# The experts' weights of a vision tower: eleven loads, issued in one iteration or one to an iteration

## The chip, the cores and the metric

The kernel runs on one core of one Trainium2 chip. The metric is the device time of one execution in microseconds (us), as the median of several runs. The engines are named as in the profile: PE (TensorE, PEld its weight loads), DVE (VectorE), ACT (ScalarE), POOL (GpSimd) and SP (SyncE, which only issues DMAs here).

## What is computed

A one-layer vision tower over 16 sequences of 256 patches, 512 features wide. A state-space kernel makes the tokens, a class token is put before each sequence (so 257 tokens each), attention follows, and last a layer of experts. Only that last layer matters here:

```python
h = h + _L0_ffn_ref(_layernorm(h, axis=-1), ...)
...
g = flat @ shared_gate.T                      # a shared expert, all tokens
u = flat @ shared_up.T
shared_out = jax.nn.sigmoid(g) * u @ shared_down.T
logits = flat @ router_w.T                    # the router
weights = jax.nn.softmax(logits, axis=-1)
top_w, top_idx = jax.lax.top_k(weights, TOPK) # 2 of 8 experts
...
ge = jnp.einsum('nh,eih->nei', xb, wg)        # routed experts, in bf16
ue = jnp.einsum('nh,eih->nei', xb, wu)
he = jax.nn.sigmoid(ge) * ue
de = jnp.einsum('nei,ehi->neh', he, wd)
routed = (comb...[:, :, None] * de)....sum(axis=1)
return x + shared_out.reshape(Bs, Ss, Hs) + routed.reshape(Bs, Ss, Hs)
```

The hidden width is 352, cut into chunks of 128, 128 and 96 (HID_CHUNKS, HC = 3). The features are cut into KC = 4 chunks of 128.

## The kernel before

The experts' phase (`phase_experts`) has three stages, one after the other:

1. **First stage.** A loop over t from -1 to 15, on every engine, over tiles of 256 tokens (the last tile holds the 16 class tokens). Iteration t routes tile t + 1, normalises tile t + 2 (from t = 0 on) and does a part of the shared expert for earlier tiles. Which part depends on t modulo 3, so three kinds of iteration follow each other: `leads(t)` (t = 0, 3, ...), `follows(t)` (t = 1, 4, ...), and the rest.
2. **Routed stage.** 72 tiles of 128 rows that were sorted by expert go through gate, up and down in bf16.
3. **Late stage.** The rest of the shared expert, the gathering of the routed rows, and the output.

What each engine does in iteration t of the first stage, as far as the change touches it:

- POOL: `pool_sum` for tile t + 2 (two adds, L495 and L497, of the layernorm's mean), `add_normed(t + 1)` (L1594), `pool_sum_squares` (L495 and L497 again, for the variance), `scatter(t, 0)` and `scatter(t, 1)` (L1603: four indirect DMAs that write the routed rows of tile t to `expert_rows_by_region` in memory), and its half of `scale(t + 2)` (L1588), which makes `normed_ring`.
- PE: the router's matmuls (L1663), the mean (L506), a transposition of rows (L1673), parts of the shared expert (L1693 gate and up, L1700 and L1703 down), the variance (L528), and the places (L1683 to L1686), for which it waits for DVE's `router_mask` (L1975).
- DVE: the logits (L1944, L1946), centring (L511), `store_rows` (L2007: one half of the tile's turned rows goes to the buffer `rows`, of four slots), the choice of experts (L1964 to L1975), the places (L1982 to L2000) and its half of the scale (L1935). ACT stores the other half of the rows (L1860) and squares (L517).

Two facts set the order. The slots of `rows` are used again after four halves, so `store_rows(t + 1)` on DVE waits until the scatters of tile t - 1 have landed:

```python
s, m = QT * t, min(P, width(t))
dve.wait_ge(rows_turned, s + 1)
if s >= 4:
    dve.wait_ge(scattered[s % 4], 16 * PICKS * (s // 4))
```

And the weights of the routed experts are float32 in memory and bf16 on the chip. Their loads are issued by POOL, on the same DMA queue (q0 software_dynamic in the profile) as the scatters. SP's transfers are on another (q1). PE waits for all eleven loads (`weights_in`, 16 * (2 * KC + HC)) only after its first stage. The eleven are four of `gate` and four of `up` (128x2816 each, 704 KB as they land) and three of `down` (128x8x512 or 96x8x512, 1024 or 768 KB as they land).

Of the kernel before, what the change touches and what calls it, by code (L numbers as in the profile page):

```python
# [23 lines left out]
P = 128  # L24
SEQS, CHANNELS, STATES = 16, 256, 64
FEATURES = 512
KC = FEATURES // P
# [6 lines left out]
HID_CHUNKS = [(0, 128), (128, 128), (256, 96)]  # L34
HC = len(HID_CHUNKS)
# [1322 lines left out]
def phase_experts(nc, outer, arrays, out, resid, c, wt, scratch, shared_in, tiles):  # L1358
# [22 lines left out]
    def width(t):  # L1381
        return SEQS if t == SEQS else CHANNELS

    def normed_wait(engine, t):
        if t >= READY:
            engine.wait_ge(ln.out_done, 2 * (t + 1 - READY))

    def home_free(engine, t):
        if t >= RING:
            gone = t - RING  # L1390
            engine.wait_ge(rows_turned, QT * (gone + 1))
            engine.wait_ge(residual_done, gone + 1)
            if gone in LATER:
                n = LATER.index(gone)
                engine.wait_ge(kept_out[n % 2], 16 * (n // 2 + 1))
            else:
                engine.wait_ge(gu_done, HC * (EARLY.index(gone) + 1))

    def tokens(t):
        return resid[:, :, t * CHANNELS:t * CHANNELS + width(t)]  # L1400
# [17 lines left out]
    with ExitStack() as ctx:  # L1418
# [3 lines left out]
        def sem(name):  # L1422
            return outer.enter_context(nc.semaphore(name))

        gate, up, down = (wt[k] for k in ("gate", "up", "down"))
# [64 lines left out]
        weights_in = sem("weights_in")  # L1490
# [44 lines left out]
        with nc.Block() as block:  # L1535
# [46 lines left out]
            @block.gpsimd  # L1582
            def _(pool):
                def scale(t):
                    pool.wait_ge(ln.inv_done, t + 1 - READY)
                    home_free(pool, t)
                    w = width(t)
                    nc.gpsimd.tensor_tensor(normed[:, t % RING, BY_DVE:KC, 0:w], ln.centred[:, BY_DVE:KC, 0:w],  # L1588
                                            ln.inv[:, 0:w].unsqueeze(1).to_broadcast([P, KC - BY_DVE, w]),
                                            ALU.mult).then_inc(ln.out_done, 1)  # L1590

                def add_normed(t):
                    normed_wait(pool, t)
                    nc.gpsimd.tensor_tensor(tokens(t), tokens(t), normed[:, t % RING, :, 0:width(t)],  # L1594
                                            ALU.add).then_inc(residual_done, 1)

                def scatter(t, j, m):
                    if 0 <= t:
                        pool.wait_ge(picked_done, t + 1)
                        s = QT * t + j  # L1600
                        pool.wait_ge(rows_stored, s + 1)
                        for k in range(PICKS):
                            nc.gpsimd.indirect_dma_start(  # L1603
                                xs, bass.IndirectOffsetOnAxis(ap=picked[0:m, s, k:k + 1], axis=0),
                                rows[0:m, s % 4, :], None).then_inc(scattered[s % 4], 16)

                nc.gpsimd.memset(lower_b[:], 1.0).then_inc(routing_ready, 1)
                nc.gpsimd.memset(running[:], 0.0).then_inc(routing_ready, 1)
                nc.gpsimd.memset(ones_b[:], 1.0).then_inc(routing_ready, 1)
                nc.gpsimd.iota(region[:], [[REGION, EXPERTS]], base=0, channel_multiplier=0,  # L1610
                               allow_small_or_imprecise_dtypes=True).then_inc(routing_ready, 1)
                nc.gpsimd.iota(number[:], [[0, 1]], base=0, channel_multiplier=1,
                               allow_small_or_imprecise_dtypes=True).then_inc(routing_ready, 1)
                pool.wait_ge(routing_ready, 1)
                nc.gpsimd.affine_select(out=lower_b[:], in_=lower_b[:], compare_op=ALU.is_gt, fill=0.0, base=0,
                                        pattern=[[1, P]], channel_multiplier=-1).then_inc(routing_ready, 1)
                nc.gpsimd.tensor_copy(ident_b[:], c["ident"][:]).then_inc(routing_ready, 1)
                for t in range(-1, TILES - 1):
                    coming = READY <= t + 2 < TILES
                    if coming:  # L1620
                        ln.pool_sum(pool, tokens(t + 2), t + 2 - READY, width(t + 2))
                    add_normed(t + 1)
                    if coming:
                        ln.pool_sum_squares(pool, t + 2 - READY, width(t + 2))
                    scatter(t, 0, P)
                    scatter(t, 1, P)
                    if coming:
                        scale(t + 2)
                    if t == -1:
                        for name in ("gate", "up"):  # L1630
                            src = arrays[name].rearrange("(k p) n -> p k n", p=P)
                            for k in range(KC):
                                nc.gpsimd.dma_start(wt[name][:, k, :], src[:, k, :]).then_inc(weights_in, 16)
                        by_rows = arrays["down"].rearrange("(e r) n -> r e n", e=EXPERTS)
                        for i, (first, count) in enumerate(HID_CHUNKS):
                            nc.gpsimd.dma_start(down[0:count, :, i, :], by_rows[first:first + count]).then_inc(weights_in, 16)
                scatter(SEQS, 0, SEQS)
                for i in range(ROUTED_TILES):
                    pool.wait_ge(out_done, i + 1)
                    nc.gpsimd.dma_start(ys[i * P:(i + 1) * P, :], rows_out[:, i % 3, :]).then_inc(out_sent[i % 3], 16)  # L1640
                for k in range(3):
                    pool.wait_ge(out_sent[k], 16 * (ROUTED_TILES // 3))
                pool.wait_ge(returned_done, 1)
                for o, (t, j) in enumerate(order):
                    m, s = min(P, width(t)), QT * t + j
                    if o >= GOT:
                        pool.wait_ge(summed, o - GOT + 1)
                    for k in range(PICKS):
                        nc.gpsimd.indirect_dma_start(  # L1649
                            got[0:m, o % GOT, k, :], None, ys,  # L1650
                            bass.IndirectOffsetOnAxis(ap=returned[0:m, s, k:k + 1], axis=0)).then_inc(got_done[o % GOT], 16)
                for k in range(GOT):
                    pool.wait_ge(got_done[k], 16 * PICKS * len(range(k, SUBS, GOT)))

            @block.tensor
            def _(pe):
# [40 lines left out]
                def shared_down(bank, t, j, m):  # L1697
                    tok = slice(j * P, j * P + m)
                    for i, (_, count) in enumerate(HID_CHUNKS):
                        nc.tensor.matmul(bank[0:m, j, :], hid[0:count, i, tok], down_shared[0:count, i, :],  # L1700
                                         start=(i == 0), stop=False, skip_group_check=True)
                    for k in range(KC):
                        ins = nc.tensor.matmul(bank[0:m, j, k * P:(k + 1) * P], tokens(t)[:, k, tok],  # L1703
                                               c["ident"][:], start=False, stop=(k == KC - 1),
                                               skip_group_check=True)
                    return ins
# [544 lines left out]
```

## Time and profile before

| | |
|---|---|
| median of three runs | 1485.66 us (1483.48 to 1488.76) |
| the profiled execution | 1493.7 us, of which its span is 1491.9 us |
| mean granted clock of PE in it | 0.969 of full speed |
| PE busy in the span | 1350.1 us, 90% |
| DVE, ACT, POOL busy | 848.0, 711.0 and 541.0 us |
| first stage of the experts | from about 907 to about 1203 us |
| queue q0 (software_dynamic) | 34.94 MB over the whole span |

The profiled execution is 8.0 us longer than the median of the three timed runs. Times of the trace are us from the start of its span. A row of the timeline gives start, duration, engine, line and operation, with the tile written before the arrow and those read after it; in square brackets stands how long the engine was idle before it and what ended that.

### The profile page before, as it was taken

To read this page: it belongs to the slowest core of one execution; us is meant where nothing else is said; L and a number is where in the kernel's file an instruction comes from. 1 tells how busy PE (TensorE), PEld (TensorE's weight loads), DVE (VectorE), ACT (ScalarE), POOL (GpSimd) and SP (SyncE) were. 2 spreads that over 40 slices of the span, in tenths; PEclk is the share of its full clock that TensorE was granted. 3 is DMA by queue.
4 is the path that set the end of the run, shared out by engine and by line. 5 is a ranking of instruction groups with operands and counts; after the bars stand their busy time and mean duration, and the time that the engine had idled before them with its cause. 6 is when DMAs were issued, how large, how long until landed. Compare 5 with 4: busy or idle time off the path is not lost. (4 is left out here: it accounts for less than half of the span.)

```text
span 1491.9 us, 28743 instructions
## 1 busy us (share of the span) xinstructions
PE 1350.1 (90%) x9933; PEld 1100.4 (74%) x9957; DVE 848.0 (57%) x2183; ACT 711.0 (48%) x1540; POOL 541.0 (36%) x525
## 2 busy tenths in 40 slices
PE   0789898999999999999999988499999989999998
PEld 0788657888888888888888867376677756666675
DVE  7999635555555655555555544255655445555454
ACT  4566526455455554555555533265656524444100
POOL 3988511111111111111111116466777612222764
PEclk9999988999999999999999987799999989999998
DMA  8000299300000000000000016710110133332563
GB/s 235 2 1 1 81 386 385 108 0 0 0 0 0 0 0 0 0 0 0 0 0 0 4 37 131 163 43 29 48 49 33 58 101 117 117 116 97 170 198 126
DMA packets 71693, 105.76 MB, mean 71 GB/s; under 512 B 7824, under 2 KB 56144, under 8 KB 71360
## 3 DMA queue, kind: packets, MB, share of 16 engines
q1 hardware_dynamic: 57872, 69.80, 14.1%
q0 software_dynamic: 13744, 34.94, 8.4%
q8 instruction: 47, 0.77, 0.2%
q14 instruction: 30, 0.25, 0.1%
HBM read 48.79 MB, written 64.59 MB: 76 GB/s over the span
## 5 line engine op out<-in xcount | busy, mean ns | idle before, releaser
L565 POOL TENSOR_TENSOR ln_out<-ln_centred,ln_inv 128x1024 f32<-128x1024 f32 x16 | 38.0, 2376 | 356.1 <-PE bank L841 333.8
L1029 ACT COPY prob_t<-turned 128x512 f32<-128x512 f32 x128 | 75.1, 587 | 186.3 <-PE turned L750 186.3
L822 PE MATMUL bank<-qkv_input_hi,qk_weights_hi 128*128 128x256 f32 x512 | 156.9, 306 | 0.0
L458 PE MATMUL s4d_acc<-mix,prod_re 128*128 128x128 f32 (+1 forms) x512 | 100.7, 279 | 55.0 <-DVE mix L422 44.0
L822 PE MATMUL bank<-qkv_input_lo,qk_weights_hi 128*128 128x256 f32 x512 | 145.7, 285 | 0.0
L822 PE MATMUL bank<-qkv_input_hi,qk_weights_lo 128*128 128x256 f32 x512 | 145.6, 284 | 0.0
L495 POOL TENSOR_TENSOR ln_pair<-ln_square 128x512 f32<-128x512 f32 (+1 forms) x33 | 43.1, 1305 | 249.0 <-ACT ln_square L517 249.0
L1022 ACT ACTIVATE prob<-scores,neg_max 128x257 f32<-128x257 f32 x256 | 119.5, 479 | 2.5 <-DVE neg_max L1140 2.5
L458 PEld LDWEIGHTS s4d_acc<-mix,prod_re 128*128 128x128 f32 x512 | 78.6, 194 | 56.9 <-issue 44.0
L822 PEld LDWEIGHTS bank<-qkv_input_hi,qk_weights_hi 128*128 128x128 f32 x512 | 98.6, 193 | 3.7 <-issue 3.7
L1140 DVE TENSOR_REDUCE neg_max<-scores 128x2 f32<-128x514 f32 x128 | 82.9, 687 | 30.7 <-PE scores L740 29.7
L460 PE MATMUL s4d_acc<-mix,prod_im 128*128 128x128 f32 (+1 forms) x512 | 99.7, 277 | 0.0
L822 PEld LDWEIGHTS bank<-qkv_input_lo,qk_weights_hi 128*128 128x128 f32 x512 | 99.4, 194 | 0.2 <-issue 0.2
L822 PEld LDWEIGHTS bank<-qkv_input_hi,qk_weights_lo 128*128 128x128 f32 x512 | 98.8, 193 | 0.0
L1640 POOL DMA_DIRECT2D expert_out_by_tile<-expert_out x72 | 39.0, 542 | 141.5 <-ACT expert_out L1909 138.2
L841 PE MATMUL bank<-v_weights_hi,qkv_input_hi 128*128 128x256 f32 x256 | 77.2, 302 | 6.4 <-ACT values L1052 5.9
L1150 DVE TENSOR_SCALAR prob<-prob,inv_denom 128x256 f32<-128x256 f32 x256 | 79.6, 354 | 4.5
L862 PE MATMUL bank<-feats_hi,out_weights_hi 128*128 128x256 f32 x256 | 76.6, 299 | 5.4 <-ACT values L1052 3.7
L750 PE MATMUL turned<-ident,prob 128*128 128x128 f32 x512 | 80.9, 281 | 0.2 <-ACT prob_t L1029 0.2
L765 PE MATMUL weighed<-prob_t,values 128*64 128x128 f32 x1024 | 74.9, 284 | 6.4 <-DVE feats_lo L1161 5.0
L740 PE MATMUL scores<-keys,queries 64*128 64x257 f32 x512 | 75.9, 414 | 5.2 <-POOL ln_out L565 5.2
L460 PEld LDWEIGHTS s4d_acc<-mix,prod_im 128*128 128x128 f32 x512 | 78.5, 194 | 0.0
(315 smaller groups left out, 3735.2 us busy)
## 6 DMA issues: line engine op xcount, KB each, us to landing
expert_rows_by_region<-zeros SPq DMA_DIRECT2D x34, 1024.0 KB, 10.7
expert_rows<-expert_rows_by_region SPq DMA_DIRECT2D x72, 128.0 KB, 2.0
expert_out_by_tile<-expert_out POOLq DMA_DIRECT2D x72, 128.0 KB, 2.0
out<-store SPq DMA_DIRECT2D x32, 256.0 KB, 2.2
coef<-in_x SPq DMA_DIRECT2D x4, 1024.0 KB, 15.3
gate<-in_gate POOLq DMA_DIRECT2D x4, 704.0 KB, 10.7
up<-in_up POOLq DMA_DIRECT2D x4, 704.0 KB, 23.0
kept_normed<-normed_ring SPq DMA_DIRECT2D x5, 512.0 KB, 2.6
```

Source lines behind the costliest of these rows:

```text
L458: nc.tensor.matmul(out, prod_re[:, half, k].rearrange("p a b -> p (a b)"), moving, start=True, stop=False)
L460: ins = nc.tensor.matmul(out, prod_im[:, half, k].rearrange("p a b -> p (a b)"), moving, start=False, stop=True)
L740: ins = nc.tensor.matmul(scores[:, u % 2, hh, 0:KEYS], queries[rows, pair, qt * P:(qt + 1) * P], kt[rows, pair, :], start=True, stop=True)
L750: ins = nc.tensor.transpose(turned[:, hh, k, :], prob[:, u % 2, hh, k * P:(k + 1) * P], c["ident"][:])
L765: ins = nc.tensor.matmul(fsum[rows, qt * P:(qt + 1) * P], v[:, k, head * HEAD_DIM:(head + 1) * HEAD_DIM], prob_t[:, u % 2, hh, k, :], star ...
L822: ins = nc.tensor.matmul(proj[:, query, :], ws[:, which, k, cols], xs[:, k, :], start=(k == 0 and n == 0), stop=(k == KC - 1 and n == 2))
L841: ins = nc.tensor.matmul(proj[:, half, :], xs[:, k, qt * P:(qt + 1) * P], ws[:, k, cols], start=(k == 0 and n == 0), stop=(k == KC - 1 and ...
L862: nc.tensor.matmul(proj[:, OUT_SLOT[oc], :], ws[:, k, cols], fs[:, k, :], start=(k == 0 and n == 0), stop=False)
L1022: nc.scalar.activation(prob[:, u % 2, hh, :], scores[:, u % 2, hh, 0:KEYS], ACT.Exp, bias=neg_max[:, u, hh:hh + 1], accum_out=denom[:, u, ...
L1029: nc.scalar.copy(prob_t[:, u % 2], turned[:]).then_inc(turn_stored, 1)
L1140: nc.vector.tensor_reduce(neg_max[:, u, :], scores[:, u % 2, :, 0:KEYS], AX.X, ALU.max, negate=True).then_inc(max_done, 1)
L1150: nc.vector.tensor_scalar(prob[:, u % 2, hh, 0:CHANNELS], prob[:, u % 2, hh, 0:CHANNELS], inv_denom[:, u, hh:hh + 1], None, ALU.mult).then ...
```

## The change

The eleven loads are no longer issued together at the end of iteration t = -1. Each iteration from t = -1 to t = 9 issues one of them at its end: gate's four, then up's four, then down's three. Nothing else is changed. The loads, their sizes, their semaphore and the wait for it are the same.

```diff
                     if coming:
                         scale(t + 2)
-                    if t == -1:
-                        for name in ("gate", "up"):
-                            src = arrays[name].rearrange("(k p) n -> p k n", p=P)
-                            for k in range(KC):
-                                nc.gpsimd.dma_start(wt[name][:, k, :], src[:, k, :]).then_inc(weights_in, 16)
+                    part = t + 1
+                    if part < 2 * KC:
+                        name, k = ("gate", "up")[part // KC], part % KC
+                        src = arrays[name].rearrange("(k p) n -> p k n", p=P)
+                        nc.gpsimd.dma_start(wt[name][:, k, :], src[:, k, :]).then_inc(weights_in, 16)
+                    elif part < 2 * KC + HC:
+                        first, count = HID_CHUNKS[part - 2 * KC]
                         by_rows = arrays["down"].rearrange("(e r) n -> r e n", e=EXPERTS)
-                        for i, (first, count) in enumerate(HID_CHUNKS):
-                            nc.gpsimd.dma_start(down[0:count, :, i, :], by_rows[first:first + count]).then_inc(weights_in, 16)
+                        nc.gpsimd.dma_start(down[0:count, :, part - 2 * KC, :],
+                                            by_rows[first:first + count]).then_inc(weights_in, 16)
```

On POOL's queue of instructions, from the end of iteration t = -1 (L1594 is its `add_normed(0)`) to the end of t = 0, this stood before:

```order
L1594 TENSOR_TENSOR resid<-resid,normed_ring 128x4x256
L1633 DMA gate<-in_gate 128x2816 x4
L1633 DMA up<-in_up 128x2816 x4
L1636 DMA down<-in_down 128x8x512 x2
L1636 DMA down<-in_down 96x8x512
L495 TENSOR_TENSOR ln_pair<-resid 128x512
L497 TENSOR_TENSOR ln_pair<-ln_pair 128x256
L1594 TENSOR_TENSOR resid<-resid,normed_ring 128x4x256
L495 TENSOR_TENSOR ln_pair<-ln_square 128x512
L497 TENSOR_TENSOR ln_pair<-ln_pair 128x256
L1603 DMA expert_rows_by_region<-token_rows,picked 34816x512 x4
L1588 TENSOR_TENSOR normed_ring<-ln_centred,ln_inv 128x512
```

All eleven loads stood ahead of every scatter (L1603). From the same place on POOL, this stands now:

```order
L1594 TENSOR_TENSOR resid<-resid,normed_ring 128x4x256
L1633 DMA gate<-in_gate 128x2816
L495 TENSOR_TENSOR ln_pair<-resid 128x512
L497 TENSOR_TENSOR ln_pair<-ln_pair 128x256
L1594 TENSOR_TENSOR resid<-resid,normed_ring 128x4x256
L495 TENSOR_TENSOR ln_pair<-ln_square 128x512
L497 TENSOR_TENSOR ln_pair<-ln_pair 128x256
L1603 DMA expert_rows_by_region<-token_rows,picked 34816x512 x4
L1588 TENSOR_TENSOR normed_ring<-ln_centred,ln_inv 128x512
L1633 DMA gate<-in_gate 128x2816
L495 TENSOR_TENSOR ln_pair<-resid 128x512
L497 TENSOR_TENSOR ln_pair<-ln_pair 128x256
```

One load stands ahead of the first four scatters, and one more goes between the scale of each iteration and the sums of the next. The same view of the other engines (PE, DVE, ACT, SP) shows no instruction moved; lines below the edit have a number two higher.

## Rows read from the trace of the kernel before

**Rows 1.** Stretches: us; busy us PE, PEld, DVE, ACT, POOL; clock; DMA share, GB/s.
```profile
912.80:917.40 4.60, 4.53 (x18) 3.81 (x19) 1.25 (x11) 1.87 (x2) 4.60 (x8) 0.50 0.95 182
933.10:966.40 33.30, 14.36 (x66) 9.49 (x65) 7.83 (x28) 6.81 (x9) 11.89 (x11) 0.69 0.87 179
960.80:963.00 2.20, 2.18 (x11) 1.67 (x12) 1.52 (x11) 1.85 (x3) 0.00 (x0) 0.50 0.00 0
966.40:984.40 18.00, 16.80 (x90) 12.36 (x90) 10.27 (x31) 10.83 (x14) 12.18 (x11) 1.00 0.09 30
...
1003.60:1019.00 15.40, 14.22 (x77) 10.29 (x76) 9.51 (x29) 8.02 (x12) 12.01 (x11) 1.00 0.18 69
1019.00:1035.00 16.00, 14.80 (x78) 10.49 (x77) 9.85 (x30) 9.63 (x12) 12.16 (x11) 1.00 0.10 34
```

**Rows 2.** Timeline from 946 to 966 us: the longest waits of DVE and of PE.
```profile
957.76 0.69 DVE L2007 CAST token_rows<-turned_rows 128x512 bf16<-128x512 f32 x1 [19.22 <-DMA expert_rows_by_region<-token_rows,picked]
...
960.82 0.19 PE L1683 MATMUL router_bank<-router_mask,tokens_ahead 128*128 128x8 bf16 x1 [18.30 <-DVE router_mask L1975]
```

**Rows 3.** The loads' lines: ns min/median/max of an issue, first and last start.
```profile
L1633 POOL DMA_DIRECT2D gate<-in_gate x4: 551/566/759, 910.9 to 912.7; - x4
...
DMA to landing us min/median/max: 6.7/16.4/28.2
...
L1636 POOL DMA_DIRECT2D down<-in_down x3: 883/974/983, 915.3 to 917.1; - x3
...
DMA to landing us min/median/max: 32.7/36.9/39.8
```

**Rows 4.** The scatters' line L1603, from 905 to 932, then from 950 to 1195 us.
```profile
DMA to landing us min/median/max: 28.1/29.2/30.4
...
L1603 POOL DMA_INDIRECT expert_rows_by_region<-token_rows,picked x56: 956/962/1147, 977.6 to 1187.9; - x56
...
DMA to landing us min/median/max: 2.4/2.4/3.3
```

**Rows 5.** Timeline, iterations t = -1 and t = 0 (POOL, DVE, PE).
```profile
910.92 2.39 POOL L1633 DMA_DIRECT2D gate<-in_gate  x4
...
911.67 0.29 DVE L1971 TENSOR_TENSOR router_ties<-router_ties,earlier 128x128 f32<-128x128 f32 x1
...
912.87 0.19 PE L1683 MATMUL router_bank<-router_mask,tokens_ahead 128*128 128x8 bf16 x1 [3.15 <-DVE router_mask L1975]
...
917.91 1.37 POOL L495 TENSOR_TENSOR ln_pair<-resid 128x512 f32<-128x512 f32 x1
...
919.36 0.72 POOL L497 TENSOR_TENSOR ln_pair<-ln_pair 128x256 f32<-128x256 f32 x1
...
920.80 0.68 PE L506 MATMUL ln_stats_bank<-ln_pair,mean_w 128*128 128x256 f32 x2
```

**Rows 6.** Timeline, POOL and DVE side by side, t = 0 and t = 5.
```profile
923.91 1.38 POOL L495 TENSOR_TENSOR ln_pair<-ln_square 128x512 f32<-128x512 f32 x1 [1.51 <-ACT ln_square L517]
924.19 1.24 DVE L1970 TENSOR_TENSOR router_ties<-router_weights 128x128 f32<-128x128 f32 x1
...
925.47 0.76 DVE L1971 TENSOR_TENSOR router_ties<-router_ties,earlier 128x128 f32<-128x128 f32 x1
...
1021.05 2.35 POOL L1594 TENSOR_TENSOR resid<-resid,normed_ring 128x1024 f32<-128x1024 f32 x1
...
1021.65 0.42 DVE L1928 TENSOR_TENSOR hid_shared<-sig_shared,gate_up 128x256 f32<-128x256 f32 x1 [3.38 <-ACT sig_shared L1847]
```

**Rows 7.** Timeline of iteration t = 4, undisturbed (POOL, PE, DVE).
```profile
1004.99 0.72 POOL L497 TENSOR_TENSOR ln_pair<-ln_pair 128x256 f32<-128x256 f32 x1
...
1007.03 0.68 PE L506 MATMUL ln_stats_bank<-ln_pair,mean_w 128*128 128x256 f32 x2
...
1008.89 0.68 DVE L2007 CAST token_rows<-turned_rows 128x512 bf16<-128x512 f32 x1
...
1010.14 1.37 POOL L495 TENSOR_TENSOR ln_pair<-ln_square 128x512 f32<-128x512 f32 x1 [2.12 <-ACT ln_square L517]
```

## The prediction, made before the changed kernel was run

> **What bounds the kernel now.** I read the busy time by stretches of one iteration of the first stage, then the timeline of the stretch that stands out, then the loads' and scatters' own lines with their times to landing, and last the timeline around the loads and in an undisturbed iteration.
>
> By stretches [rows 1], an undisturbed iteration of the first stage takes 15.4 us (t = 4, a "follows") or 16.0 us (t = 5, the third kind), with PE busy 14.22 and 14.80 us of it at a clock of 1.00. PE bounds these. One stretch is different: t = 1, from 933.1 to 966.4, takes 33.3 us, and PE has 14.36 us of work in it. The DMA share is 0.87 there, against 0.18 in t = 4.
>
> The brackets in the timeline say why [rows 2]. DVE stands 19.22 us in front of its store of the turned rows (L2007), waiting for a scatter to land. PE in turn waits 18.30 us for the router mask that DVE makes behind that store. ACT and POOL wait for DVE in the same stretch.
>
> The scatter is late because of what lies ahead of it. The eleven loads are issued from 910.92 on, and POOL goes on to its sums at 917.91 [rows 5]. Gate's and up's land 6.7 to 28.2 us after their issue, down's 32.7 to 39.8 us after, so the last one at about 917.1 + 39.8 = 956.9 [rows 3]. The four scatters of tile 0 come next on that queue and land 28.1 to 30.4 us after their issue. From 950 on a scatter lands in 2.4 us, at most 3.3 [rows 4]. DVE's store starts at 957.76 [rows 2], right behind the last load. So the queue is served in order, as far as these rows go, and the wait is the backlog of loads.
>
> **What the change removes.** There are two candidates, and only one is on the path.
>
> *The backlog.* With it gone, t = 1 should take what t = 4 takes: 33.3 - 15.4 = 17.9 us less. The next stretch, t = 2, took 18.0 us where t = 5 took 16.0, with 16.80 against 14.80 us of PE work in it. This too belongs to the stall: after it the granted clock stands at 0.50 (960.8 to 963.0), which is the 1.2 GHz level, PE works off late what it should have done in t = 1, and 2.0 us of it spill over. Without the pause there is nothing to drop the clock. Together **-19.9 us**.
>
> *POOL's issue time.* Eleven loads hold POOL from 910.92 to 917.91, 7.0 us. This looks like a gain as well, but nobody waits for it: POOL's sums end at 919.36 + 0.72 = 920.08, and PE comes to the mean (L506) at 920.80, with no wait, straight from its own earlier work [rows 5]. I count it as 0. The cover is 0.72 us wide, so before the change it was just enough.
>
> **What the change adds.** Ten iterations, t = 0 to 9, get one issue each between the scale and the sums: 0.57 us for a gate (up's four are of the same shape), 0.97 for a down [rows 3]. Behind the issue on POOL stand the sums for the mean, the add, and the sums of squares. In t = 4 the sums of the mean end at 1004.99 + 0.72 = 1005.71 and PE reads them at 1007.03: 1.32 us of cover, and 0.97 fits in. The sum of squares comes at 1010.14 after 2.12 us of idle, waiting for ACT [rows 7]. So both waits hide the issue, and I cost it at **0**. If the cover were gone, it would be seven times 0.57 and three times 0.97, 6.9 us.
>
> Do the scatters now wait behind the one load ahead of them? The load is issued when the stretch begins (1003.6 in t = 4), and the scatters of this iteration cannot be issued before the sum of squares is done, at 1010.14 + 1.37 = 1011.5, so 7.9 us after it. A load with nothing ahead of it lands in 6.7 us [rows 3]; for a down, larger by 1024/704, my estimate is at most 9.7. Even then there is room: the store (L2007) at 1008.89 needs only scatters that were issued before 1003.6, at least 5.3 us earlier [rows 1, 7], and those lie ahead of the load. The weights themselves are needed after the first stage, whose scatters run until 1187.9 [rows 4]; the last load is issued in t = 9, some 170 us after the first. Late weights are no risk.
>
> **What moves closer.** POOL's sums of the mean in t = 0 start after one issue instead of eleven: 910.92 + 0.76 (the longest gate issue) = 911.68 instead of 917.91. There DVE is in the middle of choosing experts for tile 0, with a two-input operation at 911.67 (L1971) and another behind it (L1972), and PE idles 3.15 us for its result [rows 5]. What happens when such operations meet POOL's sums can be read in t = 0: L1970 takes 1.24 us beside L495, L1971 takes 0.76 us beside L497, where L1971 alone takes 0.29 [rows 5, 6]. From the start of L495 to the end of the second held operation is 925.47 + 0.76 - 923.91 = 2.32 us. Put at 911.68, the second held operation (now L1972) ends at 914.00. Before, L1971's start to PE's places was 912.87 - 911.67 = 1.20 us, of which L1971 and L1972 are twice 0.33 (0.29 and a gap of 0.04, as between 924.19 + 1.24 and 925.47), leaving 0.54. So PE goes on at 914.54 to 914.6 in place of 912.87: **+1.7 us**, and from there on PE, which has no other slack up to L506, carries it through.
>
> The bounds of this term: 0, if both engines miss each other and the low clock (0.50 from 912.8 to 917.4, rows 1) ends no later than now; and 3.8 us if the reduction behind (L1973) is held too by POOL's add, which would end at 911.68 + 1.38 + 0.72 + 2.35 = 916.13 [rows 5 to 7], plus 0.54, against 912.87. I take 1.7, since L1928, which reads one operand from PSUM and so only one from SBUF, takes its usual 0.42 us within POOL's L1594 [rows 6]; the reduction also reads one SBUF operand.
>
> The Trainium skill, SBUF — State Buffer, section "Who interferes with whom", says the same in its own way: a DVE instruction with two SBUF inputs contends with a GpSimd instruction that reads SBUF, and the one that came first holds the port for its whole length, while a tensor_reduce never contends on this chip. The trace agrees for the two-input case (1.24 us against 0.29); no row here has the reduction beside POOL's add. By that rule the term is 1.7, and without it 3.8 would be as good a choice.
>
> **The sum.** -19.9 + 0 + 0 + 1.7 = -18.2 us. Against the profiled execution: 1493.7 - 18.2 = 1475.5 us. That execution is 8.0 us above the median of the three runs, so for the median I expect 1485.66 - 18.2 = **1467.5 us**. What comes behind the first stage starts from its end and shifts with it.
>
> **The rivals.** A measurement of this kernel tells about 0.3%, 4.5 us, from no change, so faster means below 1481.2 us.
>
> *The issues are not hidden.* If PE's mean or variance came to wait for POOL in each of the ten iterations, 6.9 us go back: 1485.66 - 18.2 + 6.9 = 1474.4. Against it speaks 1.32 us of cover in the kind of iteration that has least. For it: PE already waits for POOL before the variance in undisturbed iterations. Chance 0.10.
>
> *The stall is smaller without the profiler.* The profiled execution is 8.0 us longer than the median; were all of it in this stall, the gain is 18.2 - 8.0 = 10.2 and the time 1475.5. The stall is made of transfers at full DMA share, which speaks for its being real in every run. Chance 0.10.
>
> *No change.* Something with a time of its own, that I did not find, ends the first stage or the next one, and takes up the 18 us. The low DMA share from 966 on speaks against a transfer [rows 1]. 1485.7, chance 0.04.
>
> *Slower: one load to an iteration holds up every scatter.* The mechanism is DVE's store waiting for the scatters, now in ten iterations instead of one. It begins when a load is still ahead of the scatters so long that they land after the next store. They are issued at least 7.9 us after the load, and the store comes at least 5.3 us after the end of their iteration: so the load must take over 13.2 us in place of 6.7. Each microsecond above costs 10 us, and the kernel ends slower by 4.5 us when each wait is (18.2 + 4.5) / 10 = 2.3 us, so at a landing time of 15.5 us; at 16 us the time is 1467.5 + 28 = 1495.5. The loads of gate and up had a median of 16.4 us, which is in that region, but with other loads ahead of them. Chance 0.03.
>
> *My forecast:* 0.73, with a range of its own of 1463 to 1471 (the two bounds of the contention term, -1.7 and +2.1, and the spread of the runs of some 2.6 us).
>
> **How the numbers follow.** Leaving out the two last rivals, 0.07, the range has to reach both partial cases, at 1474.4 and 1475.5: 1462.5 to 1476. Faster than 1481.2 are the forecast and the first two rivals, 0.93; within 0.3% 0.04; slower 0.03.
>
> **What would show it.** In the profile after: no wait of DVE for a scatter in t = 1, the stretch near 15.4 us and the next near 16.0, the clock at 1.00 in both; scatters landing in 2.4 to 3.3 us from the first; each load landing in 7 to 10 us; L1971 and L1972 longer in t = -1, and PE's first wait for the mask 4.8 to 4.9 us instead of 3.15; no idle time of PE before L506. The forecast is wrong if a wait of the same kind turns up in later iterations, if POOL's sums are read as soon as they end, or if the first stage ends 18 us earlier and the routed stage doesn't start earlier.

## The result, and the profile after

| | before | changed | |
|---|---|---|---|
| median | 1484.57 us (4 runs, 1483.23 to 1488.76) | 1469.14 us (4 runs, 1465.29 to 1473.44) | ratio 0.9892, 95% interval 0.9857 to 0.9927 |
| profiled execution | 1493.7 us, span 1491.9 | 1465.29 us, span 1463.5 | |

The kernel became 15.4 us faster by the medians. The forecast was 1467.5 us, 18.2 us faster; 1469.14 lies within its range of 1462.5 to 1476. The spans are 28.4 us apart, and most of what exceeds 15.4 has nothing to do with the change. To see that, one needs marks that are the same in both kernels. I take PE's first router matmul in the stage (L1663, now L1665) and PE's mean (L506) of each iteration. These are the marks of the changed kernel:

```profile
898.61 1.92 PE L1665 MATMUL router_bank<-router,normed_ring 128*128 128x8 f32 x16 [0.85 <-PEq L696]
...
916.18 0.68 PE L506 MATMUL ln_stats_bank<-ln_pair,mean_w 128*128 128x256 f32 x2
...
931.94 0.68 PE L506 MATMUL ln_stats_bank<-ln_pair,mean_w 128*128 128x256 f32 x2
...
947.66 0.68 PE L506 MATMUL ln_stats_bank<-ln_pair,mean_w 128*128 128x256 f32 x2
...
966.83 0.68 PE L506 MATMUL ln_stats_bank<-ln_pair,mean_w 128*128 128x256 f32 x2
```

And these are the same marks in the timeline of before (its first mean, at 920.80, stands in [rows 5]):

```profile
907.30 1.92 PE L1663 MATMUL router_bank<-router,normed_ring 128*128 128x8 f32 x16 [0.85 <-PEq L696]
...
936.60 0.68 PE L506 MATMUL ln_stats_bank<-ln_pair,mean_w 128*128 128x256 f32 x2
...
972.16 0.68 PE L506 MATMUL ln_stats_bank<-ln_pair,mean_w 128*128 128x256 f32 x2
...
991.34 0.68 PE L506 MATMUL ln_stats_bank<-ln_pair,mean_w 128*128 128x256 f32 x2
```

Differences of neighbouring marks, in us, with a name for each interval that the rest of the text uses:

| interval | A: start to mean of t = 0 | B: to mean of t = 1 | C: to mean of t = 2 | D: to mean of t = 3 | A to D |
|---|---|---|---|---|---|
| before | 13.50 | 15.80 | 35.56 | 19.18 | 84.04 |
| changed | 17.57 | 15.76 | 15.72 | 19.17 | 68.22 |

So the change has two effects here: -19.84 us in C and +4.07 us in A, with 0.05 us in B and D. The sum is -15.8 us, close to the 15.4 of the medians. The other 12.6 us of the spans lie outside these intervals. The stage starts 8.7 us earlier (898.61 against 907.30), though not one instruction ahead of it differs, and from the mean of t = 3 to the end it takes 496.7 us instead of 500.6. That last difference is not in the iterations that issue the remaining loads: from the mean of t = 3 to the last mean, of t = 14, before took 183.15 us and the changed kernel 183.07. It lies behind the last mean (317.4 us against 313.6), and this tail differs by as much between two profiles of one and the same kernel (316.9 us in e2 and 311.4 in e9, below). No third effect shows.

By stretches, with the columns of [rows 1], the changed kernel in A, B, C and D:

```profile
898.61:916.18 17.57, 10.57 (x62) 9.34 (x62) 8.74 (x24) 3.57 (x5) 8.47 (x12) 0.71 0.35 83
916.18:931.94 15.76, 14.49 (x83) 11.99 (x83) 9.84 (x30) 10.14 (x14) 11.22 (x11) 1.00 0.27 76
931.94:947.66 15.72, 14.53 (x80) 10.55 (x79) 9.95 (x30) 9.17 (x13) 12.90 (x12) 1.00 0.43 96
947.66:966.83 19.17, 17.98 (x96) 13.02 (x95) 9.83 (x30) 10.83 (x15) 14.06 (x12) 1.00 0.38 83
```

PE is busy 14.53 of 15.72 us in C and its clock is 1.00; the pause of [rows 2] is gone. The DMA share is 0.27 to 0.43 where it was 0.87: the same bytes, spread.

The lines of the loads and of the scatters answer to [rows 3] and [rows 4]:

```profile
L1633 POOL DMA_DIRECT2D gate<-in_gate x4: 598/602/754, 902.7 to 959.9; - x4
L1633 POOL DMA_DIRECT2D up<-in_up x4: 598/598/598, 979.1 to 1029.7; - x4
...
DMA to landing us min/median/max: 6.2/6.5/8.6
```
```profile
L1637 POOL DMA_DIRECT2D down<-in_down x3: 867/956/966, 1045.0 to 1080.2; - x3
...
DMA to landing us min/median/max: 8.4/8.4/9.1
```
```profile
L1603 POOL DMA_INDIRECT expert_rows_by_region<-token_rows,picked x66: 852/962/1147, 921.6 to 1176.9; - x66
...
DMA to landing us min/median/max: 2.1/2.4/3.3
```

Alone in the queue, a load of gate or up lands in 6.2 to 8.6 us and one of down in 8.4 to 9.1. No scatter of the whole stage takes more than 3.3 us.

Interval A, the one that grew, is in this timeline of the changed kernel (POOL, DVE, PE from the first load on):

```profile
902.73 0.75 POOL L1633 DMA_DIRECT2D gate<-in_gate  x1 [0.48 <-issue]
902.97 1.98 DVE L1973 TENSOR_TENSOR router_ties<-router_ties,earlier 128x128 f32<-128x128 f32 x1
903.50 1.28 POOL L495 TENSOR_TENSOR ln_pair<-resid 128x512 f32<-128x512 f32 x1
904.87 0.72 POOL L497 TENSOR_TENSOR ln_pair<-ln_pair 128x256 f32<-128x256 f32 x1
904.98 0.76 DVE L1974 TENSOR_TENSOR router_above<-router_above,router_ties 128x128 f32<-128x128 f32 x1
905.55 2.39 POOL L1594 TENSOR_TENSOR resid<-resid,normed_ring 128x1024 f32<-128x1024 f32 x1
905.77 0.29 DVE L1975 TENSOR_REDUCE router_rank<-router_above 128x16 f32<-128x128 f32 x1
906.10 1.87 DVE L1977 TENSOR_SCALAR router_mask<-router_rank 128x16 bf16<-128x16 f32 x1
908.03 0.19 PE L1685 MATMUL router_bank<-router_mask,tokens_ahead 128*128 128x8 bf16 x1 [7.00 <-DVE router_mask L1977]
```

POOL's sums now start 0.77 us after the issue of the first load, and three DVE operations on the way to the mask are held, each to within 0.2 us of the end of a POOL operation: the two-input ones to 904.95 and 905.74, and then the mask's tensor_scalar to 907.97, the end of POOL's add. PE waits 7.00 us instead of 3.15.

### The profile page after: what moved, and what is told of

It reads as the page before. It is cut to its first block and busy times, and to the rows that moved or that the text cites. A ratio compares the mean times of both kernels' runs of the same rounds, so it can differ in the third digit from the quotient of the medians.

```text
span 1463.5 us, 28743 instructions
## 1 busy us (share of the span) xinstructions
PE 1338.4 (91%) x9933; PEld 1092.5 (75%) x9957; DVE 849.4 (58%) x2183; ACT 710.5 (49%) x1540; POOL 542.1 (37%) x525
## 3 DMA queue, kind: packets, MB, share of 16 engines
HBM read 48.79 MB, written 64.59 MB: 77 GB/s over the span
## 5 line engine op out<-in xcount | busy, mean ns | idle before, releaser
L495 POOL TENSOR_TENSOR ln_pair<-ln_square 128x512 f32<-128x512 f32 (+1 forms) x33 | 43.2, 1309 | 244.8 <-ACT ln_square L517 244.8
L1140 DVE TENSOR_REDUCE neg_max<-scores 128x2 f32<-128x514 f32 x128 | 82.8, 686 | 29.3 <-PE scores L740 28.4
L1150 DVE TENSOR_SCALAR prob<-prob,inv_denom 128x256 f32<-128x256 f32 x256 | 79.5, 353 | 4.5
```

The source lines that it names most:

```text
L1140: nc.vector.tensor_reduce(neg_max[:, u, :], scores[:, u % 2, :, 0:KEYS], AX.X, ALU.max, negate=True).then_inc(max_done, 1)
L1150: nc.vector.tensor_scalar(prob[:, u % 2, hh, 0:CHANNELS], prob[:, u % 2, hh, 0:CHANNELS], inv_denom[:, u, hh:hh + 1], None, ALU.mult).then ...
```

## The experiments

Two theories stood after the traces. **The backlog**: the queue serves loads and scatters in order, and what C lost before was the loads' time ahead of tile 0's scatters, passed on by the wait for a free slot of `rows`. **The sums**: A grew because POOL's sums and add came forward into DVE's choice of experts. The rivals were other sizes of the stall (down's loads alone, or all or nothing), a second path by which the backlog slows the kernel, and the load itself as the cause in A. All intervals are read from the same marks as above.

| run | A | B | C | D | A to D | PE's wait for the mask |
|---|---|---|---|---|---|---|
| before | 13.50 | 15.80 | 35.56 | 19.18 | 84.04 | 3.15 |
| changed | 17.57 | 15.76 | 15.72 | 19.17 | 68.22 | 7.00 |
| e1_four_first | 16.06 | 15.77 | 15.72 | 19.17 | 66.72 | 4.95 |
| e2_sums_after_mask | 13.54 | 15.76 | 15.72 | 19.18 | 64.20 | 3.15 |
| e3_add_after_mask | 15.01 | 15.76 | 15.72 | 19.18 | 65.67 | 5.17 |
| e4_eight_first | 13.95 | 15.77 | 22.07 | 19.19 | 70.98 | 3.15 |
| e5_six_slots | 13.54 | 15.79 | 15.71 | 23.53 | 68.57 | 3.15 |
| e6_burst_later | 16.90 | 21.39 | 16.99 | 39.41 | 94.69 | 6.65 |
| e7_six_first | 13.94 | 15.77 | 15.71 | 19.17 | 64.59 | 3.15 |
| e8_changed_again | 17.02 | 15.77 | 15.72 | 19.17 | 67.68 | 6.85 |
| e9_sums_after_mask_again | 13.48 | 15.77 | 15.72 | 19.18 | 64.15 | 3.15 |

### e1_four_first: gate's four loads together, the rest spread

```diff
-                    part = t + 1
-                    if part < 2 * KC:
+                    for part in range(0, 4) if t == -1 else range(t + 4, min(t + 5, 11)):
+                        if part < 2 * KC:
...
```

> Gate's four loads are issued together at the end of iteration t = -1, then one load to an iteration (up's from t = 0 on, down's from t = 4). Theory (the sums): in the changed kernel the first interval, from PE's first router matmul to its first mean (L506), grew from 13.5 to 17.6 us because POOL's sums and add came forward into DVE's choice of experts. Four issues take 2.4 us, so the sums start after DVE has made the mask: the interval goes back to 13.5 us, PE's first wait for the mask to 3.15 us, and the four loads, landed some 15 us after their issue, hold up no store: the intervals of t = 1 and t = 2 stay 15.8 and 15.7. Time 1469.1 - 4.1 = 1465.0 us. Rival (the load): a load issued or moving in the first iteration is itself what slows DVE or PE; then the interval stays 17.6 or grows, and the time is 1469 or more.

Measured: median 1473.93 us, ratio to before 0.9872 (0.9842 to 0.9902). Half a miss. The backlog's part came as expected: four loads first, and C stays 15.72. But A is 16.06, not 13.5. The sums do start later, and yet the mask is caught:

```profile
910.06 2.39 POOL L1633 DMA_DIRECT2D gate<-in_gate  x4
...
911.81 1.97 DVE L1977 TENSOR_SCALAR router_mask<-router_rank 128x16 bf16<-128x16 f32 x1
912.43 1.31 POOL L495 TENSOR_TENSOR ln_pair<-resid 128x512 f32<-128x512 f32 x1
```

The tensor_scalar starts at 911.81 and takes 0.17 us where nothing holds it, so it could have ended at 911.98, before the row of L495 begins at 912.43. It ends at 913.78, just behind L495. So the hold begins up to 0.6 us before the POOL operation's row does. The same shows in the changed kernel, where L1973 starts 0.53 us before L495 and is held to its end. What POOL does in that time, no row says.

The longer wait for the mask (4.95 instead of 3.15) is 1.80 of the 2.56 us by which A grew. The other 0.76 come between the places and the mean, where PE is busy without a pause in every run; what differs is the granted clock. It stands at 0.50 when PE comes out of its wait and goes back to 1.00 at a moment that is not the same in each run: 6.0 us after the places here, 3.5 us in e3 (below), 4.5 in the kernel before ([rows 1], 917.40). By stretches, first e1 and then e3:

```profile
913.84:919.84 6.00, 6.00 (x21) 5.01 (x22) 3.53 (x10) 1.87 (x2) 3.03 (x2) 0.50 1.04 208
919.84:922.54 2.70, 2.70 (x21) 2.53 (x21) 0.42 (x1) 1.48 (x2) 0.00 (x0) 0.98 1.07 219
```
```profile
906.92:910.40 3.48, 3.48 (x15) 3.03 (x16) 3.04 (x10) 1.87 (x2) 2.36 (x1) 0.50 0.57 113
910.40:914.34 3.94, 3.94 (x28) 3.64 (x27) 0.42 (x2) 1.49 (x2) 0.00 (x0) 1.00 0.00 0
```

From the places to the mean PE takes 8.70 us in e1, 7.42 in e3, 7.93 before, and 8.15 and 7.76 in the two profiles of the changed kernel. So A carries some tenths of a microsecond that depend on when the clock rises; PE's wait for the mask is the cleaner measure of the sums' effect.

### e2_sums_after_mask: POOL's sums wait for the mask

```diff
                     if coming:
+                        if t == 0:
+                            pool.wait_ge(mask_done, 1)
                         ln.pool_sum(pool, tokens(t + 2), t + 2 - READY, width(t + 2))
```

> The changed kernel, with one wait added: POOL starts its sums for the mean in t = 0 only after DVE has made the mask of tile 0. Theory (the sums): first interval 13.5 us as before the change, PE's wait for the mask 3.15 instead of 7.00 us, time 1465.0 us. Rival (the load): the one load is there as in the changed kernel, so the interval stays 17.6 and the time 1469.

Measured: median 1467.07 us, ratio to before 0.9845 (0.9813 to 0.9877). The load is where it is in the changed kernel, the sums start behind the mask, and A is 13.54 with the wait back at 3.15 us:

```profile
910.90 0.19 PE L1687 MATMUL router_bank<-router_mask,tokens_ahead 128*128 128x8 bf16 x1 [3.15 <-DVE router_mask L1979]
910.93 1.26 POOL L495 TENSOR_TENSOR ln_pair<-resid 128x512 f32<-128x512 f32 x1 [0.75 <-DVE router_mask L1979]
```

The load as a cause is out. e6 (below) says the same from the other side: no load is issued in t = -1 there, POOL's sums come forward all the same, and PE's wait is 6.65 us.

### e3_add_after_mask: only the add waits

```diff
+                    if t == 0:
+                        pool.wait_ge(mask_done, 1)
                     add_normed(t + 1)
```

> The changed kernel, with the wait ahead of POOL's add (L1594) alone; its sums run beside DVE as in the changed kernel. Theory (the sums hold two operations, the add holds the mask): the two two-input operations still take about 2.0 and 0.8 us, the mask's tensor_scalar goes from 1.87 back to 0.17 to 0.3 us, so PE's wait is 3.15 + 2.2 = 5.4 us and the first interval 15.7 us. Rival: the mask's operation is slow for another reason (its place behind the held ones); then its 1.87 us and the 17.6 us stay.

Measured: 1462.73 us in its one execution, which is no basis for a comparison of times. The trace is:

```profile
903.69 1.85 DVE L1975 TENSOR_TENSOR router_ties<-router_ties,earlier 128x128 f32<-128x128 f32 x1
904.10 1.28 POOL L495 TENSOR_TENSOR ln_pair<-resid 128x512 f32<-128x512 f32 x1
905.46 0.72 POOL L497 TENSOR_TENSOR ln_pair<-ln_pair 128x256 f32<-128x256 f32 x1
905.58 0.76 DVE L1976 TENSOR_TENSOR router_above<-router_above,router_ties 128x128 f32<-128x128 f32 x1
906.37 0.29 DVE L1977 TENSOR_REDUCE router_rank<-router_above 128x16 f32<-128x128 f32 x1
906.69 0.17 DVE L1979 TENSOR_SCALAR router_mask<-router_rank 128x16 bf16<-128x16 f32 x1
```

The two two-input operations are held as before (1.85 and 0.76 us) and the mask is free (0.17). PE's wait is 5.17 us, 2.0 above 3.15, and A is 15.01, 1.5 above 13.50. This splits the longer wait: the sums cost some 2 us of it, the add another 1.8 by holding the mask (7.00 - 5.17). A itself grew by less than the wait, since the clock rose early in this run.

### e4_eight_first: the backlog at eight loads

```diff
+                    for part in range(0, 8) if t == -1 else range(t + 8, min(t + 9, 11)):
```

> Gate's and up's eight loads in t = -1, down's three in t = 0 to 2. Theory (backlog in order): eight loads had landed 943.0 in the trace of before, so tile 0's first scatters land at about 944 instead of 957, and DVE's store, due at 938.5, waits about 5.3 us instead of 19.2; the interval from the mean of t = 1 to that of t = 2 is 15.7 + 5 = 21 us, up to 22 with what the clock costs, and the first interval is 13.5. Rival (down's loads alone make the stall, by their shape of 8 rows of 512): no wait at all, 15.7 us. Rival (the stall is all or nothing once the queue holds several loads): 19 us as before.

Measured: 1475.66 us in one execution. DVE's store waits for the scatter, but shorter:

```profile
939.28 0.69 DVE L2009 CAST token_rows<-turned_rows 128x512 bf16<-128x512 f32 x1 [5.40 <-DMA expert_rows_by_region<-token_rows,picked]
```

5.40 us, with 5.3 worked out from the landing times, and C is 22.07, 6.35 above 15.72; the 0.95 beyond the wait no run takes apart. Tile 0's scatters landed 14.3 to 16.5 us after their issue, against 28.1 to 30.4 with eleven loads ahead [rows 4], up to 8.7 with six (e7) and up to 3.3 with four (e1). With four loads the stall is nothing, with eight 5.4, with eleven 19.2: it is what is left of the backlog when the store falls due. It is neither down's loads alone nor all or nothing.

### e5_six_slots: the kernel of before with six slots for the turned rows

```diff
-            rows = esb("token_rows", [P, 4, FEATURES], BF16)
+            rows = esb("token_rows", [P, 6, FEATURES], BF16)
...
-        scattered = [sem(f"rows_scattered_{k}") for k in range(4)]
+        scattered = [sem(f"rows_scattered_{k}") for k in range(6)]
...
-                    if s >= 4:
-                        dve.wait_ge(scattered[s % 4], 16 * PICKS * (s // 4))
+                    if s >= 6:
+                        dve.wait_ge(scattered[s % 6], 16 * PICKS * (s // 6))
```

SP's wait, the scatters and ACT's store, not shown, are changed in the same way.

> The kernel of before, all eleven loads in t = -1, but the buffer of turned rows has six slots instead of four (with six semaphores), so that DVE's store for tile 3 in t = 2 is the first that needs tile 0's scatters. Theory (only this wait passes the backlog on): no wait in t = 1; in t = 2 the store, due about 954.2 in the times of before, waits for scatters that land at 957.7, some 3.5 us. Intervals of the means: 13.5, 15.8, 15.7, then 19.2 + 3.5 to 4. Time 1484.6 - 19.9 + 3.5 = 1468 us, without any load moved. Rival (the backlog also slows something else, such as the transfers of SP or POOL's issues): a good part of the 19.9 us stays, 1475 or more.

Measured: median 1474.42 us, ratio to before 0.9904 (0.9875 to 0.9934). All eleven loads are issued in t = -1 as before, and C is 15.71. The wait is now in t = 2 and small:

```profile
956.49 0.69 DVE L2007 CAST token_rows<-turned_rows 128x512 bf16<-128x512 f32 x1 [4.11 <-DMA expert_rows_by_region<-token_rows,picked]
```

D is 23.53, 4.35 above 19.18. A to D is 15.5 us below before, nearly the gain of the change with no load moved. So the slot's wait is the only way by which the backlog reached the path; none of A, B and C is longer for a queue full of loads. The median is 6 us above what I expected; the kernel of before, run beside it, was also 4.7 us above its first median (1489.22).

One more rival can be settled from the traces: that a scatter is late because all DMA engines are busy, and not because of its place in the queue. SP moves 512 KB to `kept_normed` on the other queue, issued at 933.21 in the middle of the backlog. The first row is before, the second the changed kernel; the last number is the time to landing:

```profile
kept_normed<-normed_ring SPq DMA_DIRECT2D x1, 512.0 KB, 9.0
```
```profile
kept_normed<-normed_ring SPq DMA_DIRECT2D x1, 512.0 KB, 3.3
```

The busy engines cost this transfer 5.7 us. The scatters, on the loads' own queue, landed 28.1 to 30.4 us after their issue instead of 2.4 to 3.3. From this I read that most of their delay is their place in the queue.

### e6_burst_later: all eleven loads at the end of t = 0

```diff
-                    if t == -1:
+                    if t == 0:
                         for name in ("gate", "up"):
```

> The kernel of before, with all eleven loads at the end of t = 0 instead of t = -1, so behind tile 0's scatters and ahead of tile 1's. Theory: POOL's 7.0 us of issuing now stand ahead of sums that PE reads 1.3 us after they end, so the mean of t = 1 is 7.0 - 1.3 = 5.7 us late (interval 21.5 instead of 15.8); the stall moves to t = 2, where the store (due about 960) waits for tile 1's scatters, behind a last load that lands 46 us after the first issue, at about 979: 19 to 20 us of wait; and the first interval is 17 to 18 us, since nothing stands ahead of POOL's sums in t = 0. In all about 10 us slower than before. Rival (the issue time of POOL is never on the path): intervals as before but for the moved stall.

Measured: 1503.42 us in one execution, against 1489.22 for before, run beside it; A to D is 94.69, 10.65 us above before, as worked out. This run puts POOL's issue time on the path:

```profile
938.05 2.24 POOL L1633 DMA_DIRECT2D gate<-in_gate  x4
940.25 2.15 POOL L1633 DMA_DIRECT2D up<-in_up  x4
942.33 2.64 POOL L1636 DMA_DIRECT2D down<-in_down  x3
946.33 0.72 POOL L497 TENSOR_TENSOR ln_pair<-ln_pair 128x256 f32<-128x256 f32 x1
947.11 1.22 PE L506 MATMUL ln_stats_bank<-ln_pair,mean_w 128*128 128x256 f32 x2 [5.66 <-POOL ln_pair L497]
```

Seven us of issues less 1.3 us of cover gives 5.7, and the wait is 5.66 us. After it the granted clock is 0.50 (947.11 to 951.00), and C is 16.99, 1.3 above 15.72; that part I had not expected. The stall moved to t = 2, where it shows in D (39.41), 18.8 us long. A is 16.90 with PE's wait at 6.65: three two-input operations are held this time, by both sums and the add, and the mask behind them is free (0.17 us).

### e7, e8 and e9: a remedy without a wait, and both beside the changed kernel

e7 has `range(0, 6)` and `range(t + 6, min(t + 7, 11))` in the place of e1's numbers. e8 is the changed kernel and e9 is e2, both unaltered, on the chip of e7.

> Six loads (gate's four, two of up's) in t = -1, then one to an iteration from t = 0 to 4; no wait is added. With four loads first the mask's tensor_scalar was still held (1.97 us), as POOL's first sum came 0.62 us after it began. Two more issues, some 1.2 us, put the sums behind the mask. Theory: first interval 13.5 to 13.6 us with a wait of 3.15 for the mask; six loads have landed 24 us after the first issue, before tile 0's store falls due 28 us after it, and the scatters of tile 0 land behind them in time: no wait for scatters in t = 1, intervals 15.8, 15.7, 19.2. The four intervals sum to 64.2 us, 4.0 less than in the changed kernel, so the ratio to the changed kernel run beside it is 0.997. Rival: the scatters land too late by a few us with six loads ahead, and a wait of 1 to 2 us comes back in t = 1.

> The changed kernel itself, on the same chip as the two others, for a ratio between them. Theory: 15.8 us below the kernel of before; first interval 17.6 us. Rival (its gain depends on the chip): its intervals differ from those of its first profile.

> The changed kernel with POOL's sums in t = 0 behind the mask, once more, beside the changed kernel on one chip. Theory: 4.0 us below the changed kernel and 19.8 us below the kernel of before, ratio to before 0.9866. Rival: the 4.0 us of the first interval are given back later in the kernel, so the two are equal.

| | median, us (6 runs) | ratio to before (1488.72 us) | A to D |
|---|---|---|---|
| e7_six_first | 1467.36 | 0.9864 (0.9834 to 0.9895) | 64.59 |
| e8_changed_again | 1470.57 | 0.9863 (0.9832 to 0.9895) | 67.68 |
| e9_sums_after_mask_again | 1467.95 | 0.9862 (0.9828 to 0.9896) | 64.15 |

In the traces e8 and e9 do what was expected: e8 repeats A = 17 us with a wait of 6.85. e7's mask is made in 0.17 us, beginning 2.15 us ahead of the first sum, PE's wait is 3.15, and nobody waits for a scatter; its A is 13.94 where I expected 13.5 to 13.6, and the 0.4 us lie between the places and the mean (8.37 us), where the clock rises late, as in e4 (8.39 us, A = 13.95). Both remedies save 3.1 to 3.5 us in A to D against e8 (3.6 to 4.1 against the first profile of the changed kernel). In the times they lie 3.2 and 2.6 us below e8, but the runs of one kernel spread over 8 to 12 us and the three ratios to before are the same. So the remedies are shown in the stage, and not in the time of the kernel. Of the rival that the saving is given back later, the times can't say more; the intervals B to D give nothing back.

## Why the prediction came out as it did

**The backlog, -19.9 us: right in size, and in mechanism as to the wait.** C fell by 19.84 us. That 2.0 us of it come from the clock and the work put off, as I wrote, is not shown: DVE's wait alone is 19.22 of the 19.84 us, and no run changes the clock by itself. That the queue works in order is borne out by the doses (4, 6, 8 and 11 loads ahead) and by SP's transfer on the other queue.

**POOL's 7.0 us of issuing, counted as 0: right.** POOL's sums in t = 0 now end at 905.59, 10.6 us ahead of PE's mean at 916.18, and PE comes to the mean without a wait as before. e6 shows the other side: with 1.3 us of cover, 5.66 us were paid.

**Ten issues between scale and sums, counted as 0: right.** B and D are within 0.04 us of before with a load in each, C is 15.72, and the eleven intervals from the mean of t = 3 to that of t = 14 sum to 183.07 us against 183.15. A single issue took 0.60 us for gate and up and 0.96 for down, a little more than the 0.57 that I used for gate; the cover of 1.32 us held.

**Scatters behind one load, no wait: right.** 2.1 to 3.3 us to landing for all 66. Loads landed after 6.2 to 9.1 us; my 9.7 was for down the upper estimate.

**The sums that move forward, +1.7 us: wrong in size, 4.07 us in fact.** This is the step that failed. I let two DVE operations be held and then wrote that those behind are free, since they read one SBUF operand, as L1928 does [rows 6]. For the reduction that is so (0.29 us in the middle of POOL's add). For the mask's tensor_scalar it is not: it took 1.87 us. L1928 was the wrong witness, since its other operand is in PSUM. A right one stood in the trace of before, outside the stage: of 256 rows of L1150, a tensor_scalar with input and output in SBUF that takes 0.35 us in the median, the longest is beside POOL's L497, and it took 0.82.

```profile
881.79 0.83 POOL L497 TENSOR_TENSOR ln_pair<-ln_pair 128x256 f32<-128x256 f32 x1
...
881.95 0.82 DVE L1150 TENSOR_SCALAR prob<-prob,inv_denom 128x256 f32<-128x256 f32 x1
```

My upper bound of 3.8 us came from the reduction being held, which it was not. The 4.07 lie above even that bound; that they are near it is luck in part, since the same add is the cause but holds another operation, the mask right behind the reduction. PE's first wait for the mask, which I had put at 4.8 to 4.9 us, is 7.00. Of the 4.07 us, 3.85 are this longer wait, and 0.22 come after it (from the places to the mean, 8.15 us instead of 7.93), which is within what the moment of the clock's rise moves.

The Trainium skill has this case too, on the page SBUF — State Buffer, section "Who interferes with whom": copy, cast and tensor_scalar can enter a two-port mode, when their operands meet its conditions, and then contend with GpSimd, besides the two-input operations. I had used the sentences on tensor_tensor and tensor_reduce alone. The runs agree with it as far as they go: the mask's tensor_scalar took 1.87 and 1.97 us beside POOL's add and sum, 0.17 without. That the mode is the reason is not shown by any run.

**The sum.** -19.9 + 1.7 = -18.2 was forecast, -15.8 is read in the stage, -15.4 in the medians. The 2.4 us between forecast and stage are the one step. Started from 1485.66, -15.8 would have given 1469.9. The median of 1469.14 is nearer to the forecast only because the kernel of before came out 1.1 us lower this time, at 1484.57, and that is luck. Also, the two bounds and the spread of 2.6 us add up to some 1463 to 1472, not 1471.

**The rivals.** Issues that are not hidden: absent, B, D and the later intervals are unchanged. A smaller stall without the profiler: not so, since the medians fell by what the traces show. No change, and slower: neither came.

## What to carry to other kernels

A DMA queue that serves in order makes a cheap transfer as late as the transfers ahead of it: look for the small transfer that someone waits for and count the bytes issued before it on its queue. The remedy can be to spread the large ones (15.8 us here in the stage), to put fewer of them ahead (19.5 with six), or to give the waiter two more slots (15.5). And an instruction that is taken off an engine lets what stood behind it come forward: ask what that will now run beside, since a busy stretch that nobody waited for had kept POOL's sums out of DVE's way, and 4 of 20 us went back there.

## What the runs showed of the hardware

- **A DVE operation can be held before the POOL operation that holds it has begun in the trace.** The lead was 0.62 us in e1, 0.53 in the changed kernel, 0.38 in e8 and 0.41 in e3, each time with DMA issues directly ahead of it on POOL. DMA issues alone do not do it: in e2, DVE's two-input operations took their usual 0.29 us during an issue. With a lead of 2.15 us (e7), the mask was free; but in the same run a two-input operation behind it (the second of L1991, at 905.62) took 1.26 us and began 1.13 us before the sum's row, and none of my runs explains that. A margin of half a microsecond in the timeline was not a margin.
- **The same code takes a different time before it reaches the change.** The stage begins at 898.61 us in one profile of the changed kernel and at 908.51 in another, though both run the same instructions to that point. Over the eleven profiles it begins between 898.6 and 910.7 us. In these two kernels, before and changed, the granted clock from 200 to 250 us was 0.86 and 0.90:

```profile
200.00:250.00 50.00, 43.65 (x284) 35.29 (x284) 23.30 (x57) 20.38 (x44) 7.78 (x6) 0.86 1.09 385
```
```profile
200.00:250.00 50.00, 43.61 (x297) 34.82 (x297) 23.43 (x60) 23.40 (x54) 9.22 (x7) 0.90 1.09 385
```

The first row is before, the second the changed kernel. At the lower clock fewer matmuls began in the same 50 us (284 against 297), so the clock seems to be a part of the difference; what sets it was not tried. For a change of 0.3% in this kernel, intervals between marks inside the stage told more than six timed runs.
